# Flamingo block on one core: weight 0 as its own group of block maxima, weights 0 to 3 scaled back by GpSimd, a new order of the beginning

**Trace summary.** The page is one execution under the profiler, slowest core; times in us unless marked ns, Lnnn a source line. Parts: engine busy times, 40 slices in busy tenths (PEclk is TensorE's granted clock), DMA queues, the critical chain, the costliest instruction groups (busy, mean ns, idle before and its releaser), DMA issues.

```text
span 484.4 us, 8311 instructions
## 1 busy us (share of the span) xinstructions
PE 437.8 (90%) x2452; PEld 232.9 (48%) x2452; DVE 425.4 (88%) x856; ACT 348.1 (72%) x751; POOL 200.3 (41%) x184
## 2 busy tenths in 40 slices
PE   3776416899999999999999999999999999999996
PEld 2255314444555555555555555555555555554442
DVE  2899899999899999999999999999999999999641
ACT  2889699567677777777777777777777777777721
POOL 6301132555454555544344444444444445443110
PEclk9986555699999999999999999999999999999999
DMA  8980883388778777777677776777877777767432
GB/s 280 410 263 4 153 252 74 108 241 232 198 205 215 224 218 222 212 207 213 191 222 206 205 205 203 205 212 213 217 204 213 204 211 207 165 171 166 108 88 87
DMA packets 98006, 94.89 MB, mean 196 GB/s; under 512 B 79356, under 2 KB 79364, under 8 KB 97988
## 3 DMA queue, kind: packets, MB, share of 16 engines
q1 hardware_dynamic: 87056, 58.73, 46.7%
q0 software_dynamic: 9792, 35.66, 22.9%
q10 hardware_dynamic: 1140, 0.28, 0.4%
HBM read 59.00 MB, written 16.78 MB: 156 GB/s over the span
## 4 chain that ended last, share of the span: by engine, by line
PE 73%; DVE 14%; DMA 4%; issue 4%; DVEq 2%; POOL 1%; ACT 0%; SPq 0%; POOLq 0%; ACTq 0%
PE psF L886 62%; PE psS L857 5%; PE psX L778 5%; DVE wt L1023 3%; DMA wt<-qb 2%; DVE w_amax L970 2%; DMA w_rows<-in_L_ffn_weight 2%; DVE qb L1014 1%; DVEq L1069 1%; DVE w_rows L1006 1%; DMA late<-w_rows 1%; PE psT L865 1%; DVE late L1098 1%; DVE qb L1137 1%; DVE xve L1127 1%
## 5 line engine op out<-in xcount | busy, mean ns | idle before, releaser
L886 PE MATMUL psF<-wt,late 128*128 128x512 f16 x1536 | 349.9, 382 | 4.9 <-DMA late<-w_rows 4.5
L886 PEld LDWEIGHTS psF<-wt,late 128*128 128x128 f16 x1536 | 148.9, 99 | 175.8 <-issue 12.0
L479 POOL DMA_INDIRECT picked<-in_ctx,idx x64 | 93.2, 1456 | 178.0 <-issue 131.1
L644 ACT ACTIVATE ob<-psF,pow 128x512 bf16<-128x512 f32 x64 | 43.7, 684 | 52.3 <-PE psF L886 52.0
L549 ACT ACTIVATE xve<-xve,up 128x128 f32<-128x128 f32 x256 | 78.0, 390 | 2.8 <-DVE up L1120 2.6
L494 POOL TENSOR_TENSOR xve<-qb,down 128x1024 f32<-128x1024 bf16 x32 | 60.6, 1894 | 42.4 <-DVE qb L1137 42.4
L636 ACT ACTIVATE w_rows<-xve 128x1024 f16<-128x1024 f32 x32 | 33.8, 1057 | 53.9 <-POOL xve L494 53.9
L857 PE MATMUL psS<-xt,fold 128*64 128x128 f32 x512 | 39.1, 300 | 15.1 <-ACT xt L579 14.4
L778 PE MATMUL psX<-ident,xs 128*128 128x128 f32 x256 | 38.1, 298 | 12.3 <-ACT xt L579 7.8
L857 PEld LDWEIGHTS psS<-xt,fold 128*64 128x64 f32 x512 | 30.7, 149 | 27.8 <-ACT xt L579 16.7
L1098 DVE SCALAR_TENSOR_TENSOR late<-picked,prob,xs 128x1024 f32<-128x1024 f32 x32 | 40.9, 1279 | 2.3 <-DMA out_x<-late 1.9
(11 more groups left out here) (83 smaller groups left out, 355.9 us busy)
## 6 DMA issues: line engine op xcount, KB each, us to landing
xs<-in_x SPq DMA_DIRECT2D x32, 512.0 KB, 3.5
out_x<-late SPq DMA_DIRECT2D x31, 512.0 KB, 4.1
late<-in_L_xattn_W_q SPq DMA_DIRECT2D x4, 1024.0 KB, 14.6
w_rows<-in_L_ffn_weight SPq DMA_DIRECT2D x4, 512.0 KB, 7.9
w_rows<-in_L_ffn_weight POOLq DMA_DIRECT2D x4, 512.0 KB, 10.0
picked<-in_ctx,idx POOLq DMA_INDIRECT x64, 5.5
late<-w_rows SPq DMA_TRANSPOSE x64, 3.0
out_x<-late SPq DMA_DIRECT2D x2, 256.0 KB, 2.0
```

What stands on the lines that cost most here:

```text
L479: pool.indirect_dma_start(picked[:, r, j, :], None, ctx_sets.rearrange("b n d -> (b n) d"), bass.IndirectOffsetOnAxis(idx8[:, r, j:j + 1], 0),
L644: act.activation(ob[:, r, h * HALF:(h + 1) * HALF], psF[h][:], ACT.Copy, scale=pow2[:, h:h + 1]).then_inc(ob_done, 1)
L886: mm = pe.matmul(psF[h][:], part[:, r, k, :], wt[:, w, k, h * HALF:(h + 1) * HALF], start=(i == 0), stop=(i == STEPS - 1))
```

**Old kernel.**

| | before |
|---|---|
| time, median of 3 | 488.19 us (487.39 to 488.93) |
| the profiled execution's own time | 486.22 us |
| its span | 484.4 us |
| PE busy | 437.8 us (90%) |
| DVE busy | 425.4 us (88%) |
| ACT busy | 348.1 us (72%) |
| POOL (GpSimd) busy | 200.3 us (41%) |

**Computes.**

```python
x = x + tanh(g_xattn[0]) * attn(layernorm(x), ctx, W_q, b_q, router, itok)   # top 2 of the 64 sets
x = x + tanh(g_ffn[0]) * ffn(layernorm(x), weight)

def _per_block_dequant(w):                       # blocks of 128 x 128 of the weight
    amax = jnp.clip(jnp.max(jnp.abs(wv), axis=(1, 3), keepdims=True), AMAX_EPS, None)
    q = (wv * (FP8_MAX / amax)).astype(jnp.float8_e4m3fn).astype(jnp.float32)
    return (q * (amax / FP8_MAX)).reshape(m, n)

def ffn(x, weight):
    out = jnp.matmul(per_token_dequant(x), per_block_dequant(weight).T).astype(jnp.bfloat16)
```

**Patch.** The block maxima are found in groups of weights (0), (1 to 3), (4 to 7) instead of (0, 1), (2, 3), (4 to 7). For weights 0 to 3 one GpSimd instruction a weight scales the turned values back into float32 (into the rows of the weight, which are free by then); ACT copies them to float16 in one instruction, and DVE subtracts that copy in one instruction. Before, ACT and DVE each scaled back by eight instructions a weight, one for each block; weights 4 to 7 stay that way. The loads begin with weights 0 to 3 and then tile 0. The fixed lists ahead of the loop are put in a new order on all engines. In the listing, the new order of SyncE's list and the end of ACT's are cut.

```diff
--- before.py
+++ after.py
@@ -75,10 +75,10 @@
     SCALE = 1.0 / float(np.sqrt(D))
     WQ_CHUNKS = 4
     STEPS = 3 * KB
-    GROUPS = ((0, 2), (2, 4), (4, OB))
+    GROUPS = ((0, 1), (1, 4), (4, 8))
     HB = OB // NH
     WH = HB * KB
-    assert HB == GROUPS[1][1] and D == NH * HALF and 2 * N == P and OB == KB and B == 4
+    assert HB in [end for _, end in GROUPS] and D == NH * HALF and 2 * N == P and OB == KB and B == 4
 
     with ExitStack() as ctx:
         def sb(name, shape, dt):
@@ -217,6 +217,7 @@
         w_t_done = sem("w_t_done")
         w_q_done = sem("w_q_done")
         w_turn_allowed = sem("w_turn_allowed")
+        w_xd_done = sem("w_xd_done")
         w_turned = [sem(f"w_turned{odd}") for odd in range(2)]
         w_hi_done = sem("w_hi_done")
         w_lo_done = sem("w_lo_done")
@@ -309,6 +310,10 @@
         def w_cols(w):
             return slice(w * KB, (w + 1) * KB)
 
+        def w_order(w):
+
+            return [0, 1, 2, 3].index(w) + 1
+
         def turned_q(w):
 
             return wt[:, 1, :, w * P:(w + 1) * P].bitcast(BF16)
@@ -343,12 +348,12 @@
                 ks = slice(c * KB // WQ_CHUNKS, (c + 1) * KB // WQ_CHUNKS)
                 sp.dma_start(wq_rows[:, ks, :], w_q.rearrange("(k p) d -> p k d", p=P)[:, ks, :]).then_inc(ld_wq[c], 16)
 
-            load_x(first(0))
             load_w(0)
             load_w(1)
             load_w(2)
+            load_w(3)
+            load_x(first(0))
             load_wq(0)
-            load_w(3)
             load_wq(1)
             load_wq(2)
             load_wq(3)
...
@@ -431,6 +436,13 @@
 
         @block.gpsimd
         def _(pool):
+            def w_dequantise(w):
+
+                pool.wait_ge(wdown_done, w // HB + 1)
+                pool.wait_ge(w_turned[w % R2], 16 * (w // R2 + 1))
+                pool.tensor_tensor(blocks(w_rows[:, w, :]), turned_q(w), wide(w_down[:, w_cols(w)]),
+                                   ALU.mult).then_inc(w_xd_done, 1)
+
             def load_late():
 
                 for w in range(HB, OB):
@@ -508,23 +520,27 @@
 
             mask()
             load_late()
+            w_dequantise(0)
             rstd_x(first(0))
+            w_dequantise(1)
             rstd_x(first(1))
+            w_dequantise(2)
             rstd_x(first(2))
             gather(first(0))
+            w_dequantise(3)
+            rstd_x(first(3))
             gather(first(1))
             rstd_x1(first(0))
             gather(first(2))
             dequantise(first(0))
-            rstd_x(first(3))
             rstd_x1(first(1))
             gather(first(3))
+            dequantise(first(1))
             rstd_x1(first(2))
-            dequantise(first(1))
             rstd_x(first(4))
             gather(first(4))
+            rstd_x1(first(3))
             dequantise(first(2))
-            rstd_x1(first(3))
             rstd_x(first(5))
 
             def slot(k, live):
@@ -560,6 +576,11 @@
                     act.wait_ge(w_q_done, w - R2 + 1)
                 act.activation(w_abs[:, w % R2, :], w_rows[:, w, :], ACT.Abs, scale=MAG_MUL).then_inc(w_a_done, 1)
 
+            def w_high_copy(w):
+
+                act.wait_ge(w_xd_done, w_order(w))
+                act.activation(wt[:, 0, :, w * P:(w + 1) * P], blocks(w_rows[:, w, :]), ACT.Copy).then_inc(w_hi_done, 1)
+
             def w_high(w):
 
                 act.wait_ge(wdown_done, w // HB + 1)
@@ -629,6 +650,7 @@
                 r = t.place % R2
                 if t.static() and t.number() == 0:
                     act.wait_ge(w_q_done, R2)
+                    act.wait_ge(w_lo_done, R2)
                 act.wait_ge(xd_done, count(t))
                 wait_past(act, lo_done, t.plus(-R2))
                 if not t.static() or t.number() >= R2:
@@ -674,73 +696,73 @@
             act.dma_start(g_raw[:, 0:1], g_xattn.rearrange("(a n) -> a n", a=1)).then_inc(ld_gates, 16)
             act.dma_start(g_raw[:, 1:2], g_ffn.rearrange("(a n) -> a n", a=1)).then_inc(ld_gates, 16)
 
-            x_cols(first(0))
+            bias_cols_and_gates()
             router_cols()
             w_scale_up(0)
-            bias_cols_and_gates()
             w_magnitude(0)
             w_scale_up(1)
             w_magnitude(1)
             w_scale_up(2)
             w_scale_up(3)
             w_magnitude(2)
-            w_high(0)
-            w_high(1)
+            w_high_copy(0)
+            w_magnitude(3)
+            x_cols(first(0))
+            x_cols(first(1))
             fold_less_mean()
-            w_magnitude(3)
-            x_cols(first(1))
             w_scale_up(4)
+            w_magnitude(4)
             fold_cols()
-            w_high(2)
+            w_scale_up(5)
             scores_rows(first(0))
-            w_magnitude(4)
-            w_scale_up(5)
-            w_scale_up(6)
-            exp_second(first(0))
             w_magnitude(5)
-            w_magnitude(6)
             x_cols(first(2))
             scores_rows(first(1))
+            exp_second(first(0))
+            w_high_copy(1)
+            w_scale_up(6)
             w_scale_up(7)
+            x_cols(first(3))
+            w_high_copy(2)
+            w_magnitude(6)
+            w_magnitude(7)
+            centre(first(0))
+            w_high_copy(3)
+            exp_second(first(1))
+            squares(first(0))
+            x_cols(first(4))
             scores_rows(first(2))
-            w_high(3)
-            centre(first(0))
-            exp_second(first(1))
-            w_magnitude(7)
-            squares(first(0))
-            exp_second(first(2))
             w_high(4)
             scale_tile(first(0))
+            exp_second(first(2))
             magnitude(first(0))
-            x_cols(first(3))
             centre(first(1))
             squares(first(1))
             scores_rows(first(3))
             w_high(5)
-            x_cols(first(4))
+            exp_second(first(3))
             high(first(0))
...
@@ -890,50 +912,45 @@
 
 
             pe.wait_ge(consts, 6)
-            turn_x(first(0))
-            turn_router()
             turn_maxima(0)
             turn_bias_and_gates()
+            turn_router()
             spread_maxima(0)
+            turn_maxima(1)
+            turn_x(first(0))
+            spread_maxima(1)
             fold_part(0)
-            turn_maxima(1)
-            spread_maxima(1)
             fold_part(1)
             fold_part(2)
+            turn_maxima(2)
             fold_part(3)
-            turn_maxima(2)
+            turn_x(first(1))
+            spread_maxima(2)
             router_bias()
-            spread_maxima(2)
-            turn_x(first(1))
             turn_fold()
+            turn_x(first(2))
             scores(first(0))
             sum_scores(first(0))
-            turn_x(first(2))
             scores(first(1))
+            sum_scores(first(1))
             turn_x(first(3))
-            sum_scores(first(1))
             scores(first(2))
+            turn_x(first(4))
             sum_scores(first(2))
             scores(first(3))
-            turn_x(first(4))
+            sum_scores(first(3))
+            layer(first(0), 0, 0, 8)
+            turn_x(first(5))
             scores(first(4))
-            sum_scores(first(3))
-            layer(first(0), 0, 0, 20)
-            turn_x(first(5))
+            layer(first(0), 0, 8, STEPS)
             sum_scores(first(4))
-            layer(first(0), 1, 0, 4)
+            layer(first(1), 0, 0, 8)
+            layer(first(0), 1, 0, STEPS)
+            layer(first(1), 0, 8, 16)
             scores(first(5))
-            layer(first(0), 1, 4, 20)
-            layer(first(0), 0, 20, STEPS)
-            layer(first(0), 1, 20, STEPS)
-            layer(first(1), 0, 0, 8)
-            layer(first(1), 1, 0, 12)
-            layer(first(1), 0, 8, 16)
-            layer(first(1), 1, 12, 16)
+            layer(first(1), 0, 16, STEPS)
+            layer(first(1), 1, 0, 20)
             sum_scores(first(5))
-            layer(first(1), 0, 16, 20)
-            layer(first(1), 1, 16, 20)
-            layer(first(1), 0, 20, STEPS)
             layer(first(1), 1, 20, STEPS)
 
             def slot(k, live):
@@ -1014,6 +1031,13 @@
                 dve.scalar_tensor_tensor(out=qb[:, w % R2, :], in0=w_abs[:, w % R2, :], scalar=MAG_MIN,
                                          in1=w_rows[:, w, :], op0=ALU.max, op1=ALU.subtract).then_inc(w_q_done, 1)
 
+            def w_low_difference(w):
+
+                dve.wait_ge(w_hi_done, w + 1)
+                cols = slice(w * P, (w + 1) * P)
+                dve.tensor_tensor(wt[:, 1, :, cols], blocks(w_rows[:, w, :]), wt[:, 0, :, cols],
+                                  ALU.subtract).then_inc(w_lo_done, 1)
+
             def w_low(w):
 
                 dve.wait_ge(w_hi_done, w + 1)
@@ -1161,88 +1185,88 @@
 
 
             largest(0)
+            block_maxima(0)
             largest(1)
-            block_maxima(0)
+            largest(2)
             block_scales(0)
```

(118 more changed lines are left out.)

**Effect.** New time over old: 1.0204, so slower.

The kernel became slower: 497.84 us (median of 6, 495.92 to 498.50) against 487.47 us (median of 6), ratio 1.0204 with a 95% interval of 1.0185 to 1.0222. The profiled execution took 498.50 us, its span is 496.7 us, 12.3 us longer than before.

A forecast was written before the change was run, and what follows sets the result against it. The end was taken as the moment PE starts working without gaps plus its unchanged remaining work, with DVE the limit before. Savings of 3.8 + 2 us, about 5.5 us, less a little for PE's half clock, gave 483.4 us, range 479.8 to 487.2.

The forecast's parts named there:

- The scaling back by GpSimd saves DVE 3.8 us: Ahead of the loop: splitting costs DVE 2.2 us a weight, one subtraction 1.22 us; four weights save 3.8 us.
- GpSimd's four multiplications fall into its idle time: On GpSimd, ahead of the loop: four multiplications of 1.89 us each were expected to fit where it idles.
- DVE is full ahead of the loop: Before PE works without gaps, DVE was taken as the limit: busy 9.77 of 10 us between 70 and 80 us.
- Adding up the list: DVE's work ahead of tile 0's low part: savings and deferred work, less statistics and top-two moved ahead, bring it 7 to 8 us sooner.
- the 5.5 us that were counted for later tiles: Later tiles come sooner by only about 5.5 us (3.8 + 2), as the deferred splits return as a wait ahead of half 1.
- the splits that were put off: On DVE: splits of weights 4 and 5 (4.4 us), left behind tile 0's low part by the new order.
- Weight 0 first, with its maxima alone: Start of the kernel: saves one reduction (1.21 us) and part of 8.0 us of waiting for loads, together perhaps 2 us.
- Choosing tile 3's sets ahead of tile 0's low part: On DVE: part of some 3 us of later tiles' statistics and top-two taken ahead of tile 0's low part.
- The other side: GpSimd's in-order list: statistics and gathers queue behind multiplications awaiting transposes, starving DVE for 8 us; about 491 us; slower had chance 0.13.

**Why the prediction was wrong.**

Foreseen were 483.4 us, 1% faster; measured were 497.84 us, ratio 1.0204. **The main cause is the new order of the lists, with the groups and loads that came with it:** with that alone the kernel took 499.74 us (1.0256), with the new way of scaling back alone 484.44 us (0.9951).

- *The scaling back by GpSimd saves DVE 3.8 us, and GpSimd's four multiplications fall into its idle time.* The sizes held: DVE's split went from 17.4 to 13.6 us, and the multiplications took 1.90 us each. That they cost nothing else did not: beside them two DVE instructions took 2.40 and 2.73 us instead of 1.22 and 0.29 us, 3.6 us together, and in the new order without the multiplications neither was lengthened. Alone, the new way of scaling back still gained 2.8 us by the medians (484.44 against 487.22 us). ACT's part of it also fell, from 19.3 to 9.7 + 4.2 = 13.9 us, which was not counted, though from 70 to 80 us ACT was busier than DVE (9.81 against 9.77 of 10 us); no run parts the two savings.
- *DVE is full ahead of the loop, so tile 0's low part comes when what stands ahead of it in DVE's list is added up.* This is the step that failed. Adding up the list gave 7 to 8 us sooner (its terms make 8.4 us, and the 5.5 us that were counted for later tiles are 5.8 us); it came 2 us later (85.05 instead of 83.05 us). And the layer does not begin with the low part but with the high part, which the sum left out: it comes from tile 0's rounding, which already stood ahead of the splits that were put off. That rounding began 7.0 us later (80.07 instead of 73.07 us), the high part's transpose was issued 6.3 us later, and PE began the layer 8.7 us later (90.71 instead of 82.04 us). DVE was full in the old order only because that order kept it fed. In the new one it was busy for 20.79 us of the 30 us from 10 to 40 us, against 27.10 us before. Weight 1's second rounding began at 31.20 us instead of 25.05 us; SyncE's list holds weight 1's transpose ahead of the loads of tiles 1 to 3, so these were issued at 33.80 us instead of 27.65 us; tile 1's statistics waited for its load, and so did its turning on PE, behind which the scales of weights 4 to 7 and the folded router stood. With weight 1's two roundings alone moved forward again, the kernel took 493.18 us (1.0134): 3.4 us of the loss by the ratios.
- *Weight 0 first, with its maxima alone, brings perhaps 2 us.* It brought 2.7 us at the first reduction (4.33 instead of 7.07 us) and 0.6 us at weight 0's second rounding, which stood behind the reduction of weight 4 and its load.
- *Choosing tile 3's sets ahead of tile 0's low part costs DVE a little.* What it cost was elsewhere. It sent tile 3's gathers out together with tile 0's first transpose, which then took 6.2 us to the first layer step (up to 8.1 us in other runs of the new order), where in the old order it took 3.9 us. With weight 1's roundings early and the choice put behind tile 0's low part, the transpose took 3.2 us and the kernel 490.75 us (1.0058): another 3.7 us by the ratios.
- *The other side: multiplications in GpSimd's list hold up statistics and gathers, about 491 us.* The side was right and the mechanism wrong; the kernel with these multiplications in the old order gained, and the new order without them lost more (499.74 us).

By the ratios the order costs 1.0204 - 0.9951 = 2.5%, 12.3 us of 487 us. Weight 1's rounding and tile 3's gathers account for 3.4 + 3.7 = 7.1 us of it, each uncertain by some 1.4 us by the intervals. Some 5 us are not settled. The trace of the 490.75 us run shows PE idle for 5.48 us behind half 0 of tile 0, because the new order takes tile 1's half 0 next, whose high part is not there, where the old one went on with half 1 of tile 0. The granted clock was 1.00 ahead of this wait (90 to 92.2 us) and 0.50 behind it (97.6 to 102 us), and the 40 steps behind it took 11.76 us; in the kernel before, the 56 steps from 95.89 us took 12.47 us at 1.00. To bring that high part and the last weight forward did not help (491.48 us, 1.0074); PE's old order of the halves alone was not tried, so it is not shown that these 5 us are lost there. Nor was it tried what the new groups and the new order of the loads cost by themselves.

**What to carry to other kernels.**

In a stage where engines feed each other, the sum of durations in one engine's list is only a lower bound; for each step that moves, follow what its semaphore releases in the other lists (here a rounding, that released a transpose, that stood ahead of three loads). Judge a change of method and a change of order apart: here the method gained 0.5% and the order hid it under 2.5%. A step taken early on one engine may start a transfer that collides with the one transfer that the critical engine waits for.

**What the runs showed of the hardware.**

A DMA transpose of 128 x 1024 two-byte values took about twice as long beside indirect gathers: from its issue to the first matmul that needs it went by 3.2 us to 3.9 us in the four kernels whose gathers were 7 us or more away, and 6.2 to 8.1 us in the six whose gathers were issued within 3 us of it, although they were issued by different engines. This is in line with the Trainium skill, "DMA: Bandwidth & Descriptors", section "Queues, rings and completion order": each DMA engine takes turns between the queues that have work for it, a packet at a time; so a transfer issued elsewhere shares the engines with the transpose. The trace agrees so far as the lengthening goes; no run here shows the packets of the two interleaved.

In the kernel after, two instructions of DVE ran long beside GpSimd's multiplications of 1.9 us. The first rounding of weight 1 took 2.40 us from 28.76 us, beside the first multiplication (from 28.19 us); others of its kind took 1.2 us. An instruction on two elements a row took 2.73 us from 55.33 us instead of 0.29 us, and ended with the fourth multiplication (56.10 us, 1.92 us long). In the same order of the lists without the multiplications the two took 1.22 and 0.29 us. Not every overlap costs: at 47.20 us a pair of statistics instructions on DVE beside the third multiplication took its usual 1.28 us. In the old order with the same multiplications two DVE instructions were longer by 0.6 and 0.75 us, the four multiplications took 10.0 us instead of 7.6 us, and the gain stayed.
